# GraphSAGE layer with batch and layer norm: a longer stretch in front of the branch, and two banks for the halves of a pair

## The diff under test

The front has eight groups instead of four, and the edge steps are put behind other products. x's first group is loaded ahead of the weights; the edges come over ScalarE's queue, with both neighbours of an edge in one row instead of in two further arrays. The low weights are made by VectorE instead of GpSimd, and the first product waits by chunk. In a turn, the two halves have a bank each for the spread, a bank each for the transposes, and a pair of dT buffers each, and the order of steps on TensorE, ScalarE and VectorE is another.

```diff
-FRONT = 4
+FRONT = 8
-        dT_hi = sr("dT_hi", [P, KC, P], F32R)
-        dT_lo = sr("dT_lo", [P, KC, P], F32R)
+        dT_hi = [sr(f"dT_hi{h}", [P, KC, P], F32R) for h in range(2)]
+        dT_lo = [sr(f"dT_lo{h}", [P, KC, P], F32R) for h in range(2)]
+        spread_to, turned = (pe_, p6), (px, p7)
 # sync
+            load_xT(0)
             for s, w, m in ((s_wl_in, wT_l, 0), (s_wr_in, wT_r, 1)):
                 sp.dma_start(w_raw[:, m], ...).then_inc(s, 16)
-            load_xT(0)
-            sp.dma_start(src_i ...); sp.dma_start(dst_i ...)
-            sp.wait_ge(s_pad, 1)
-            ...                       # six loads of prv_i and nxt_i
             load_xT(1)
 # tensor
-                        pe.wait_ge(s_xlp, KC * g + KC)
+                        pe.wait_ge(s_xlp, KC * g + (KC if g > 0 else 1))
                 for kc in range(KC):
                     if isinstance(g, int) and g == 0 and t == 0:
+                        pe.wait_ge(s_xlp, kc + 1)
                         pe.wait_ge(s_wcl, kc + 1)
             between = {
-                (0, 4): (sum_blocks,),
-                (1, 0): (find_first,),
-                (1, 2): (... pick_windows 0, 1, 2), (1, 3): (... 3, 4), (1, 4): (... 5, 6),
-                (2, 0): (rank_slots,),
-                (2, 4): (rank_extras,),
-                (3, 3): (sum_cover,),
+                (1, 2): (sum_blocks,),
+                (1, 4): (find_first,),
+                (2, 3): [lambda a=a: pick_windows(a) for a in range(7)],
+                (2, 4): (rank_slots,),
+                (6, 2): (rank_extras,),
+                (7, 1): (sum_cover,),
             }
 # tensor, a turn (a is the pair)
                         spread_extras(a, 0)
                     plain(0)
-                        transpose_difference(a, 0)
+                        spread_extras(a, 1)
                     plain(1)
-                        correction(a, 0)
-                        spread_extras(a, 1)
+                        transpose_difference(a, 0)
                     plain(2)
                         transpose_difference(a, 1)
                     plain(3)
-                        correction(a, 1)
+                        correction(a, 0)
+                    plain(4)
                     if u + 2 < U:
                         fill_slots(u + 2)
-                    plain(4)
+                        correction(a, 1)
 # scalar: the loads of src_i and dst_i (five pieces, EB + 2 wide) are issued first, then
+            for kc in range(KC):
+                x_high(0, 0, kc)
             for kc in range(KC):
                 act.wait_ge(s_wc, kc + 1)
                 act.activation(wc["hi"] ...)
-            for kc in range(KC):
-                x_high(0, 0, kc)
 # scalar, a turn
-                    plain(tiles_at(u - 1)[TG - 1:])
+                        copy_z(u - 1, 1)
                     ...                       # squares of the sums
+                    plain(tiles[0:2])
                         difference_high(a, 0)
-                    plain(tiles[0:2])
-                        copy_z(a, 0)
+                    plain(tiles[2:3])
                         difference_high(a, 1)
-                    plain(tiles[2:4])
+                    plain(tiles[3:4])
                         extras_high(u + 1)
+                        copy_z(a, 0)
+                    plain(tiles[4:])
                     ...                       # squares of the sums
-                        copy_z(a, 1)
 # vector: wc["lo"] between the four sums of the weights; a turn
                         difference(p, 0)
+                    x_lows(0)
                         one_hots(u + 2)
-                        difference_low(p, 0)
-                    x_lows(0)
-                        take_squares(sums_at(u - 1))
+                        difference(p, 1)
                     x_lows(1)
-                        difference(p, 1)
+                        take_squares(sums_at(u - 1))
+                        difference_low(p, 0)
                     x_lows(2)
                         difference_low(p, 1)
+                    x_lows(3)
                     ...                       # sums, extras_low, begin of pair u + 1
-                    x_lows(3)
+                    x_lows(4)
                         indices(u + 2)
```

More of the change, by code:

```diff
@@ L159, in bass_sage_batchnorm_residual_layernorm_kernel @@
         dst_i = s01("dst_i", [BP, BC, P], I32)
-        prv_i = s01("prv_i", [BP, BC, P], I32)
-        nxt_i = s01("nxt_i", [BP, BC, P], I32)
         part_i = s01("part_i", [BP, 4, BC, EB], I32)
         srcf = s01("srcf", [BP, BC, EB], F32)
-        dstf = s01("dstf", [BP, BC, EB], F32)
+        rows_f = s01("rows_f", [BP, BC, EB + 2], F32)
         e1 = {n: s01(f"e1_{n}", [BP, BC, EB], F32) for n in (
@@ L356, in load_xT @@
                              xT_part if g == G else xT_whole[g]).then_inc(s_xt[b], 16)
+            load_xT(0)
             for s, w, m in ((s_wl_in, wT_l, 0), (s_wr_in, wT_r, 1)):
                 sp.dma_start(w_raw[:, m], w.rearrange("(c p) f -> p c f", p=P)).then_inc(s, 16)
-            load_xT(0)
-            sp.dma_start(src_i[:, :, 0:EB], src.rearrange("(c b p) -> b c p", b=BP, p=EB)).then_inc(s_src, 16)
-            sp.dma_start(dst_i[:, :, 0:EB], dst.rearrange("(c b p) -> b c p", b=BP, p=EB)).then_inc(s_dst, 16)
-            sp.wait_ge(s_pad, 1)
[L365 to L371, removed]
             load_xT(1)
@@ L590, in _ @@
             between = {
-                (0, 4): (sum_blocks,),
-                (1, 0): (find_first,),
-                (1, 2): (lambda: pick_windows(0), lambda: pick_windows(1), lambda: pick_windows(2)),
-                (1, 3): (lambda: pick_windows(3), lambda: pick_windows(4)),
-                (1, 4): (lambda: pick_windows(5), lambda: pick_windows(6)),
-                (2, 0): (rank_slots,),
-                (2, 4): (rank_extras,),
-                (3, 3): (sum_cover,),
+                (1, 2): (sum_blocks,),
[4 more added lines that the diff above has]
+                (7, 1): (sum_cover,),
             }
@@ L620, in spread_extras, with times_wl @@
                     pe.wait_ge(s_spread, u + 1)
-                if 2 * u + h > 0:
-                    pe.wait_ge(s_d, 2 * u + h)
+                if u > 0:
+                    pe.wait_ge(s_d, 2 * u + h - 1)
                 to = spread[:, h * P:(h + 1) * P]
-                pe.matmul(pe_[:], to, xe_hi[:], start=True, stop=False)
-                pe.matmul(pe_[:], to, xe_lo[:], start=False, stop=True).then_inc(s_e, 1)
+                pe.matmul(spread_to[h][:], to, xe_hi[:], start=True, stop=False)
+                pe.matmul(spread_to[h][:], to, xe_lo[:], start=False, stop=True).then_inc(s_e, 1)
             def transpose_difference(u, h):
                 pe.wait_ge(s_d, 2 * u + h + 1)
-                if 2 * u + h > 0:
-                    pe.wait_ge(s_dl, 2 * u + h)
+                if u > 0:
+                    pe.wait_ge(s_dl, 2 * u + h - 1)
                 for kc in range(KC):
-                    last = pe.transpose(px[:, kc * P:(kc + 1) * P], dd[:, h, kc * P:(kc + 1) * P], ident[:])
+                    last = pe.transpose(turned[h][:, kc * P:(kc + 1) * P], dd[:, h, kc * P:(kc + 1) * P], ident[:])
                 last.then_inc(s_x, 1)
-            def times_wl(out_bank, n):
+            def times_wl(out_bank, n, h=0):
                 for kc in range(KC):
-                    hi, lo = dT_hi[:, kc, 0:n], dT_lo[:, kc, 0:n]
+                    hi, lo = dT_hi[h][:, kc, 0:n], dT_lo[h][:, kc, 0:n]
                     pe.matmul(out_bank[0:n, :], hi, wl["hi"][:, kc, :], start=kc == 0, stop=False)
@@ L648, in correction @@
                     pe.wait_ge(s_ze, 2 * u + h)
-                times_wl(pz, P).then_inc(s_z, 1)
+                times_wl(pz, P, h).then_inc(s_z, 1)
             def sum_columns(m, acc, tiles):
@@ L716, in _ @@
                     if a is not None:
-                        correction(a, 1)
+                        correction(a, 0)
+                    plain(4)
                     if u + 2 < U:
                         fill_slots(u + 2)
-                    plain(4)
+                    if a is not None:
+                        correction(a, 1)
                 pe.wait_ge(s_a1, G)
@@ L753, in copy_window, with blocks @@
                                    banks[a % 3][j][0:EB, 0:HALF], ACT.Copy).then_inc(s_got, 1)
+            act.dma_start(src_i[:, :, 0:EB], src.rearrange("(c b p) -> b c p", b=BP, p=EB)).then_inc(s_src, 16)
+            wide, block = EB + 2, BP * EB
+            def blocks(first, pattern):
+                return bass.AP(dst.tensor, first * EB - 1, [*pattern, [1, wide]])
+            act.wait_ge(s_pad, 1)
+            act.dma_start(dst_i[:, 1:BC - 1, 0:wide], blocks(BP, [[EB, BP], [block, BC - 2]])).then_inc(s_dst, 16)
+            act.dma_start(dst_i[1:BP, 0, 0:wide], blocks(1, [[EB, BP - 1]])).then_inc(s_dst, 16)
```

(82 more changed lines are left out.)

## The computation

```python
# x: 50000 x 512, fp32; src, dst: 100000 edges sorted by dst, one self-loop per row among them
summed = segment_sum(x[src], dst, num_segments=n)
cnt = segment_sum(ones, dst, num_segments=n)
aggr = summed / maximum(cnt, 1.0)[:, None]
h = aggr @ W_l.T + b_l + x @ W_r.T
h_norm = (h - mean(h, 0)) * rsqrt(var(h, 0) + 1e-5) * gamma + beta
out = layernorm(x + relu(h_norm))
```

## The kernel as it stood

| | |
|---|---|
| median of 3 runs | 2656.01 us (2655.27 to 2657.59) |
| the profiled execution | 2652.04 us, span 2650.3 us |
| TensorE matmuls busy | 1762.3 us, 66% of the span |
| VectorE, ScalarE, GpSimd busy | 1970.0, 1466.1, 1412.8 us |
| 0 to 100 us: TensorE busy, DMA share | 58.44 us, 0.47 |
| 100 to 200 us | 74.22 us, 0.34 |
| 400 to 700 us | 295.39 us, 0.81 |
| 1850 to 1950 us | 35.11 us, 0.56 |
| 1950 to 2650 us | 0.00 us, 1.00 |

### Profiler output for the unedited kernel

The page is one execution under the profiler, slowest core; times in us unless marked ns, Lnnn a source line. Parts: engine busy times, 40 slices in busy tenths (PEclk is TensorE's granted clock), DMA queues, the critical chain, the costliest instruction groups (busy, mean ns, idle before and its releaser), DMA issues.

```text
span 2650.3 us, 29633 instructions
## 1 busy us (share of the span) xinstructions
PE 1762.3 (66%) x9404; PEld 1421.6 (54%) x9404; DVE 1970.0 (74%) x3465; ACT 1466.1 (55%) x2847; POOL 1412.8 (53%) x688
## 2 busy tenths in 40 slices
PE   5589999999999999999999999997310000000000
PEld 4468777888887777888887777885200000000000
DVE  7735777788887777888887777885688766666666
ACT  3224444455555444555554444543369988888887
POOL 5334554545555555455555554554276656655554
PEclk9789999999999999999999999998655555555555
DMA  4256867888877877888877778888499999999998
GB/s 149 81 159 218 276 230 230 258 257 263 262 251 248 272 257 228 264 249 265 264 245 248 251 256 247 264 253 279 127 366 426 426 426 426 426 426 416 420 420 344
DMA packets 126763, 753.48 MB, mean 284 GB/s; under 512 B 22039, under 2 KB 22039, under 8 KB 66956
## 3 DMA queue, kind: packets, MB, share of 16 engines
q1 hardware_dynamic: 72940, 619.04, 60.7%
q0 software_dynamic: 53664, 132.51, 20.0%
HBM read 515.92 MB, written 246.22 MB: 288 GB/s over the span
## 4 chain that ended last, share of the span: by engine, by line
PE 49%; DMA 26%; DVE 11%; ACT 7%; issue 4%; POOL 2%; SPq 1%; DVEq 0%; POOLq 0%; ACTq 0%
DMA out<-hx 19%; PE pd L533 10%; PE pd L535 10%; PE pd L534 10%; PE pz L638 4%; PE pz L640 4%; PE pz L639 4%; DMA xf<-x,gi 4%; ACT hx L876 3%; ACT hx L886 2%; DVE x_lo L1032 2%; PE px L632 2%; DMA hs<-h_scratch 2%; DVE hot L1038 1%; PE pe L624 1%
## 5 line engine op out<-in xcount | busy, mean ns | idle before, releaser
L1368 POOL DMA_INDIRECT h_scratch<-zz,si x156 | 306.4, 1964 | 683.5 <-ACT zz L790 467.8
L533 PE MATMUL pd<-wc_hi,x_hi 128*128 128x512 f32 x1564 | 639.1, 409 | 40.8 <-POOL x_lo L1295 24.6
L534 PE MATMUL pd<-wc_lo,x_hi 128*128 128x512 f32 x1564 | 617.6, 395 | 7.0 <-issue 7.0
L535 PE MATMUL pd<-wc_hi,x_lo 128*128 128x512 f32 x1564 | 619.1, 396 | 0.0
L1391 POOL TENSOR_TENSOR hx<-hx,scale_b 128x2560 f32<-128x2560 f32 (+2 forms) x91 | 439.5, 4843 | 291.5 <-DMA hx<-h_scratch 250.0
L745 ACT ACTIVATE h_out<-pd 128x512 f32<-128x512 f32 x391 | 233.0, 596 | 403.5 <-PE pd L535 401.9
L533 PEld LDWEIGHTS pd<-wc_hi,x_hi 128*128 128x128 f32 x1564 | 298.3, 191 | 102.4 <-POOL x_lo L1295 24.6
L1320 POOL DMA_INDIRECT xn<-x,gi x156 | 310.3, 1989 | 47.7 <-issue 44.9
L534 PEld LDWEIGHTS pd<-wc_lo,x_hi 128*128 128x128 f32 x1564 | 298.8, 191 | 63.8 <-issue 7.3
L535 PEld LDWEIGHTS pd<-wc_hi,x_lo 128*128 128x128 f32 x1564 | 297.7, 190 | 66.0
L783 ACT ACTIVATE dT_hi<-px 128x512 fp32r<-128x512 f32 x156 | 93.3, 598 | 399.3 <-PE px L632 388.0
(11 more groups left out here) (214 smaller groups left out, 2939.3 us busy)
## 6 DMA issues: line engine op xcount, KB each, us to landing
raw<-xT_whole SPq DMA_DIRECT2D x78, 1280.0 KB
h_scratch<-h_out SPq DMA_DIRECT2D x78, 1280.0 KB
hs<-h_scratch SPq DMA_DIRECT2D x78, 1280.0 KB
hx<-x SPq DMA_DIRECT2D x78, 1280.0 KB, 20.6
hx<-h_scratch SPq DMA_DIRECT2D x77, 1280.0 KB, 15.4
out<-hx SPq DMA_DIRECT2D x77, 1280.0 KB, 18.1
xn<-x,gi POOLq DMA_INDIRECT x156
xf<-x,gi POOLq DMA_INDIRECT x156
```

Of the source, the lines that this page charges most:

```text
L533: pe.matmul(pd[i][0:n, :], hi, wc["hi"][:, kc, :], start=kc == 0, stop=False)
L534: pe.matmul(pd[i][0:n, :], hi, wc["lo"][:, kc, :], start=False, stop=False)
L535: last = pe.matmul(pd[i][0:n, :], lo, wc["hi"][:, kc, :], start=False, stop=kc == KC - 1)
L1368: pool.indirect_dma_start(out=h_dram[:, :], out_offset=by, in_=zz[:, h, :], in_offset=None, bounds_check=N + 2 * P - 1, oob_is_err=True, c ...
```

## Expected

TensorE was taken to bound the kernel up to the last correction, with a stage of untouched stores behind it. From 2656 us, 40 for the front and 8 for the last turns came off, the middle counting nothing: 2608 us, range 2585 to 2636.

## Timing with the edit

The kernel now needs 2.3% less time.

The changed kernel takes 2594.11 us (median of 4 runs, 2590.73 to 2596.68) beside 2655.64 us for the kernel before; the ratio is 0.9768, interval 0.9751 to 0.9785. The profiled execution took 2596.68 us, its span 2594.9 us, against 2652.04 and 2650.3 us.

A forecast was written before the change was run, and what follows sets the result against it.

The forecast's parts named there:

- The front: Up to the first pairs: products fill TensorE's 26 us wait, first matmul 8 us earlier, 6 us more; about 40 us gained.
- The term of 6 us: Before and around the branch: short waits and slow matmuls beside the two large gaps may give 6 us.
- The turns: Middle of the kernel: 21.1 and 7.9 us of waits for dd and dT_lo fall, but more four-product turns wait; net zero.
- the two as equal: Middle turns: shorter waits for dd and dT_lo offset by some 20 more turns with four products, 2.73 us shorter, that wait.
- The last turns: Turns without products: two banks and two dT pairs let the halves overlap, 4 us in each of two turns, 8 together.
- The way to a slower end: Round from second correction through copy, scatter and gathers to differences becomes the limit: 1 us in 75 turns, 2683 us; slower 0.07.
- the middle: Turns with products: falling waits for dd and dT_lo set equal to new waits in four-product turns, no net gain.
- the end: Last turns, where no tiles cover a pair: overlapping halves gain 4 us in each of two turns, 8 us together.

## Afterwards

### Why the forecast of the sum held, and two of its steps did not

**The main cause.** The new order of a turn, together with the second banks and dT buffers that it needs, carries most of the 61.5 us between the medians: put on the kernel before alone, it takes 2616.59 instead of 2653.63 us; taken out of the changed kernel, only 7.9 us of gain are left (2645.72 us). On top of the new turns the longer front and the new loads add some 22 us (ratio 0.9768 against 0.9852). The order has TensorE transpose the first half's difference (dd) two products behind that half's spread, the matmul with which a pair begins, instead of one. In two long turns that were read, VectorE, which first stands for 2.1 and 2.4 us before it takes gathered rows and then has 4.1 us of other work, starts that difference 7.5 and 6.2 us behind the spread; with one product between, TensorE stood for 4.8 us, with two and the second spread, for 0.4 us.

The order and the buffers were also tried apart. The old order with the new buffers took 2643.26 us, and from 190 to 1770 us TensorE waited 50.6 us for the differences, as with everything put back (50.6 us); in the changed kernel it is 9.5 us. The new order with single buffers took 2820.80 us: there ScalarE stood for 405.4 us in that stretch, in which the second half's copy waited until the first half's correction had read the one dT pair. So neither part gives the gain without the other. From the first spread to the first pair whose turn has no products, with the same work, the changed kernel is 42.9 us shorter than the one with the old order: TensorE stands for 34.8 instead of 66.8 us, and its busy time is 10.9 us shorter. A wait cost more than its own time: behind the one of 4.8 us the next four matmuls took 0.63 to 0.78 us instead of 0.39. Of the single steps within the order one was tried apart: with the place of x's low parts on VectorE put back, the changed kernel took 2597.13 us, close to its 2594.11. The others were moved together, so that it is the transposes' later place that pays is read from these waits and not isolated.

**The front: the sum came out, in part by luck.** The forecast was 40 us: 26 us of waiting for VectorE's edge chain filled with products, 8 us by an earlier first matmul, 6 us of short waits and slow matmuls. Measured up to the first spread, against the same products, it was 41.6 us. The 26.0 us wait is gone, and the first matmul came at 17.3 us where 16 was estimated, 7.3 us earlier instead of 8. The term of 6 us stood for larger pieces that partly cancel: 8.9 us of standing behind the branch are gone, and 4.0 us of short waits; TensorE's busy time grew by only 49.8 us for the 54.6 us of products, so quicker matmuls gave 4.8 us; but 9.4 us of waits that the profile puts down to GpSimd's low parts of x are new, 1.7 of them at the branch. The granted clock from 100 to 200 us rose from 0.84 to 1.00 as the gaps closed. Behind the longest stand at the branch, in the kernel before, matmuls start 0.43 us apart, and 0.23 us further on. The Trainium skill (TensorE: Matmul & The Clock Gate, Part 1) says that the array runs at 1.2 GHz after idling and at 2.4 GHz when kept busy; the trace agrees, with these two distances.

**The turns: the mechanism was named, both sizes were wrong.** The forecast set the shorter waits against the extra turns with four products and took "the two as equal". They were not. The order alone shortened the turns by 28.6 us for the same products. The longer front then gave back part: with the new turns, 20 products fewer (54.6 us) shortened them by 1626.2 - 1588.3 = 37.9 us, so 16.7 us were lost. The net is 12.0 us, forecast 0. In the old order the loss is 32.8 us, and the longer front alone takes 2649.93 instead of 2653.63 us: its 33.7 us are gained in front and lost again behind. With it alone the waits for the difference rose from 23.8 to 49.2 us between 190 and 1770 us. All of TensorE's standing grew by 19.9 us, and the other 12.8 us of the loss are matmuls that took longer.

**The last turns: the halves overlap, the size was wrong.** Forecast were 4 us in each of two turns from overlapped halves. The halves do overlap: in the second turn without products their transposes stand 0.9 us apart instead of 9.6. That turn gained 3.2 us (16.0 instead of 19.2), near the forecast. But the first takes 34.9 us, before 35.3, because TensorE waits there for the low part of the next pair's extras (11.46 us, before 17.49). It is not the halves that set this, and not the gather either: VectorE makes that low part behind a column sum, and stands for a load of h that the sum needs, 21.69 us in the kernel after and 17.36 us in the kernel before. In the kernel after:

```profile
1804.04 2.83 DVE L1109 TENSOR_TENSOR acc<-acc,hs 128x2560 f32<-128x2560 f32 x1 [21.69 <-DMA hs<-h_scratch]
1806.78 0.68 DVE L1084 TENSOR_TENSOR xe_lo<-xe,xe_hi 128x512 fp32r<-128x512 f32 x1
1807.83 0.76 PE L613 MATMUL pe<-xe_hi,spread 128*128 128x512 f32 x1 [11.46 <-DVE xe_lo L1084]
```

ScalarE had made the high part of the same extras at 1789.90 us in the kernel after, so their gather had landed some 17 us before the low part was begun. Behind the third such spread 1.7 us were lost, so that in all only 1.9 us came out where 8 were set.

**The way to a slower end** was a limit in the round from the second correction, now last, to the next differences. It did not end slower with eight groups: the new waits for the copy behind a correction are 12.7 us in all, 1.5 us at most. But the round came nearer to being the limit. From 190 to 1770 us VectorE stands for 178.8 us before it takes a pair's gathered rows, in the kernel before for 6.3 us, and of the chain of work that ended last TensorE holds 33% where it held 49% in the kernel before:

```profile
PE 49%; DMA 26%; DVE 11%; ACT 7%; issue 4%; POOL 2%; SPq 1%; DVEq 0%; POOLq 0%; ACTq 0%
```

TensorE's own waits for the differences are only 9.5 us in the same stretch, so its products covered most of that. With twelve groups in front the shorter turns gain less than half of the work taken from them, TensorE's share of that chain is 24%, and the kernel takes 2626.46 us; that the round is the reason fits, but no run isolates it.

The measured 2594.11 us lie 14 us below the forecast 2608 us and inside its range: the middle gave 12 us where 0 was set, the end 6 us less than set, the front about what was set. The other 6 us are the difference between the medians, 61.5 us apart, and the profiled spans, 55.4 us apart. That two errors point opposite ways brought the sum nearer than its steps were.

### What to carry to other kernels

Work moved into a gap is worth the gap only if the stage that it leaves can shrink: measure both stages against the same amount of work, since here the longer front gained 33.7 us and the old turns took 32.8 back. Between two engines that hand a tile to and fro, count the work that the faster one has between handing over and asking back; here the order with one more product there, and the second buffers with it, was worth 37 us by itself. Test order and buffers apart: here the buffers alone changed next to nothing (2643.26 beside 2645.72 us), and the order alone did harm (2820.80 us). Compare a stage's whole length and not only the sum of its waits: of the 32.8 us that the old turns took back, 19.9 us were standing and 12.8 us matmuls that took longer.

### What the runs showed of the hardware

With four groups in front TensorE stood for 7 us at the second matmul behind the branch, with nothing to wait for that the profile shows. The timeline of the kernel before:

```profile
132.87 0.47 PE L533 MATMUL pd<-wc_hi,x_hi 128*128 128x512 f32 x1 [1.92 <-issue]
140.30 0.79 PE L534 MATMUL pd<-wc_lo,x_hi 128*128 128x512 f32 x1 [6.97 <-issue]
...
141.32 0.63 PE L533 MATMUL pd<-wc_hi,x_hi 128*128 128x512 f32 x1
141.75 0.63 PE L534 MATMUL pd<-wc_lo,x_hi 128*128 128x512 f32 x1
...
147.08 0.39 PE L533 MATMUL pd<-wc_hi,x_hi 128*128 128x512 f32 x1
147.31 0.40 PE L534 MATMUL pd<-wc_lo,x_hi 128*128 128x512 f32 x1
```

The kernel with the new turns alone, also with four groups, shows the same (7.67 us); with eight groups it is gone. The Trainium skill (Runtime: NRT & Kernel Launch, Instruction fetch mechanics) tells of a stall of instruction fetch at a taken branch whose target is not at hand; that fits the place. The profile counts two packets of its instruction queues from 136 to 138 us, within this stand, but not for which engine; so no run here shows that TensorE waited for its fetch, nor why the longer front hides it.
